# Axial attention: projection spread to three units a step, x loaded in four pieces

**Profile.** One profiled execution on the slowest core, in us unless ns is written; L12 is line 12 of the kernel. 1 busy time (PEld: TensorE's weight loads), 2 busy tenths in 40 slices (PEclk: granted clock), 3 DMA queues, 4 the chain that ended last, 5 costly groups with the idle time before them and its releaser, 6 DMA issues.

```text
span 2845.5 us, 60252 instructions
## 1 busy us (share of the span) xinstructions
PE 2618.0 (92%) x21504; PEld 2386.3 (84%) x21504; DVE 1454.9 (51%) x2443; ACT 807.8 (28%) x1921; POOL 533.4 (19%) x609
## 2 busy tenths in 40 slices
PE   8998999999999999999999899999999999999863
PEld 8997999879998899978989789987899979988531
DVE  2226444574445644466444754448444574446752
ACT  1225222342223422243222422225222342223310
POOL 0001121121211211122111211112121221212330
PEclk9999999999999999999999999999999999999986
DMA  6550799879997799987999779997899878996899
GB/s 217 166 162 30 259 326 329 279 246 315 318 327 265 248 323 320 310 274 251 331 322 316 255 258 322 319 310 246 284 326 332 292 246 311 314 321 228 307 380 393
DMA packets 284130, 809.36 MB, mean 284 GB/s; under 512 B 20992, under 2 KB 21632, under 8 KB 283904
## 3 DMA queue, kind: packets, MB, share of 16 engines
q1 hardware_dynamic: 148736, 537.66, 51.9%
q10 hardware_dynamic: 135168, 268.45, 30.6%
HBM read 537.59 MB, written 268.44 MB: 283 GB/s over the span
## 4 chain that ended last, share of the span: by engine, by line
PE 43%; DMA 25%; issue 21%; DVE 6%; POOL 2%; ACT 1%; SPq 1%; POOLq 0%; DVEq 0%; ACTq 0%
PE psum L389 26%; DMA out<-x 17%; PE psum L374 8%; DMA x<-x 6%; DVE x L704 4%; PE psum L409 2%; POOL pr L321 1%; PE psum L443 1%; PE psum L496 1%; DMA out<-QK 1%; POOL s_hl L297 1%; PE psum L477 1%; PE psum L436 1%; DVE S L777 1%; PE psum L399 1%
## 5 line engine op out<-in xcount | busy, mean ns | idle before, releaser
L389 PE MATMUL psum<-wqkv,x 128*128 128x192 f32 x8192 | 1422.8, 329 | 11.1 <-DMA x<-x 9.9
L389 PEld LDWEIGHTS psum<-wqkv,x 128*128 128x128 f32 x8192 | 1350.7, 191 | 42.5 <-issue 11.3
L704 DVE SCALAR_TENSOR_TENSOR x<-psum,bias_o,x 128x1024 f32<-128x1024 f32 x480 | 615.1, 1283 | 309.6 <-DMA x<-x 175.6
L732 DVE TENSOR_TENSOR QK<-psum,bias_qkv 128x256 f32 (+1 forms) x512 | 216.9, 424 | 778.7 <-PE psum L389 778.7
L374 PE MATMUL psum<-s_hl,wo_hi 128*128 128x512 f32 (+1 forms) x1024 | 472.7, 462 | 130.3 <-DVE x L704 101.7
L589 ACT ACTIVATE pt<-psum 128x128 f32<-128x128 f32 x512 | 141.8, 277 | 1218.4 <-DVE QK L732 1217.0
L374 PE MATMUL psum<-s_hl,wo_lo 128*128 128x512 f32 (+1 forms) x1024 | 417.8, 408 | 0.0
L374 PEld LDWEIGHTS psum<-s_hl,wo_hi 128*128 128x128 f32 x1024 | 200.9, 196 | 199.7 <-DVE x L704 126.2
L276 POOL TENSOR_TENSOR pr<-pr,rs 128x256 f32<-128x256 f32 x128 | 78.5, 613 | 1366.4 <-DVE rs L716 1366.4
L297 POOL TENSOR_TENSOR s_hl<-S_late,s_hl (+1 forms) x182 | 231.7, 1273 | 289.3 <-ACT s_hl L567 245.3
L374 PEld LDWEIGHTS psum<-s_hl,wo_lo 128*128 128x128 f32 x1024 | 202.3, 198 | 24.5
(11 more groups left out here) (40 smaller groups left out, 1743.9 us busy)
## 6 DMA issues: line engine op xcount, KB each, us to landing
x<-x ACTq DMA_DIRECT2D x256, 1024.0 KB, 7.6
x<-x SPq DMA_DIRECT2D x480, 512.0 KB, 6.3
out<-x SPq DMA_DIRECT2D x480, 512.0 KB, 6.9
QK<-x SPq DMA_DIRECT2D x32, 512.0 KB, 9.2
out<-QK SPq DMA_DIRECT2D x32, 512.0 KB, 8.8
wqkv<-wqkv_t SPq DMA_DIRECT2D x1, 384.0 KB, 7.1
V<-wo_t SPq DMA_DIRECT2D x2, 128.0 KB, 8.0
bias_qkv<-qkv_b SPq DMA_DIRECT2D x1, 64.0 KB, 7.0
```

The costliest lines, as they stand in the source:

```text
L389: last = nc.tensor.matmul(bank[p % 2][:, r * 3 * D:(r + 1) * 3 * D], x1[slot][:, k, at:at + W], wqkv[:, k, :], start=(k == 0), stop=(k == ...
L704: nc.vector.scalar_tensor_tensor(out=x_in, in0=ps.rearrange("p a n -> p (a n)"), scalar=bias_o[:, o:o + 1], in1=x_in, op0=ALU.add, op1=ALU ...
L732: nc.vector.tensor_tensor(QK[:, :, bass.ds(s * ROWS + 2 * p, 2), :], bank[p % 2][:, 0:6 * D].rearrange("p (r q d) -> p q r d", r=2, q=3)[: ...
```

**Old kernel.**

| what | before |
|---|---|
| median of three runs | 2846.99 us (2846.28 to 2849.72) |
| profiled execution | 2847.68 us, span 2845.5 us |
| TensorE matmul busy | 2618.0 us (92%) |
| VectorE / ScalarE / GpSimd busy | 51% / 28% / 19% |
| mean granted TensorE clock | 0.975 |
| DMA | 809.36 MB, 284 GB/s over the span |
| steps of one image, 1306 to 1566 us | TensorE busy 249.52 of 260 us, DMA share 0.89, 306 GB/s, clock 1.00 |
| middle of that image, 1566 to 1660 us | TensorE busy 83.36 of 94 us, DMA share 0.71, 241 GB/s |
| from 2690 us to the end | TensorE busy 79.78 of 156 us, DMA share 0.99, 387 GB/s |
| the projection's matmuls (L374) waiting for the add L704 from 2660 us on | 20.7 us |

**Computes.**

```python
qkv = jnp.einsum('bchw,oc->bohw', x, qkv_w) + qkv_b[None, :, None, None]
q, k, v = jnp.split(qkv, 3, axis=1)                 # 64 channels each
energy_h = jnp.einsum('bqhw,bkhw->bwqk', q, k)      # 64 x 64 for each column
attn_h = jax.nn.softmax(energy_h, axis=-1)
out_h = jnp.einsum('bwqk,bkhw->bqhw', attn_h, v)
energy_v = jnp.einsum('bqhw,bkhw->bhqk', q, k)      # 64 x 64 for each row
attn_v = jax.nn.softmax(energy_v, axis=-1)
out_v = jnp.einsum('bhqk,bkhw->bqhw', attn_v, v)
out = gamma * (out_h + out_v)
out = jnp.einsum('bchw,oc->bohw', out, out_w) + out_b[None, :, None, None]
return out + x
```

**Patch.** The projection's units are numbered through, and each step from the second on carries three of them, after its first three row pairs (`beside_of`); the last three of the 12 blocks' units go into the first three turns of the middle. The x for q, k, v has two tiles of a whole step each, in place of four half tiles, in the same memory. A step's x is loaded in four pieces, one per 128 input channels, with runs of 4 KB: the first two are issued after the last row pair of the step two before, the third and the fourth after the first and second row pair of the step before. TensorE waits for all four ahead of a step's first row pair. VectorE's loops over rounds, steps and middle are written out.

```diff
@@ -17,8 +17,6 @@
 ROWS = 8
 STEPS = H // ROWS
 PAIRS = ROWS // 2
-CHUNK = 4
-SLOTS = ROWS // CHUNK
 AHEAD = 2
 ROUND = 4
 BESIDE = 3
@@ -79,12 +77,11 @@
         S = sb("S", [P, H // 2, W])
         S_late = sb("S_late", [P, LATE * PAIRS, W])
 
-        x1 = [sb(f"x1_{i}", [P, KT, CHUNK * W]) for i in range(AHEAD * SLOTS)]
+        x1 = [sb(f"x1_{i}", [P, KT, ROWS * W]) for i in range(AHEAD)]
         x2 = [sb(f"x2_{o}", [P, ROWS * W]) for o in range(OC)]
 
         x_end = [[x2[o][:] for o in range(OC)],
-                 *[[x1[n * SLOTS + o // 2][:].rearrange("p k n -> p (k n)")[:, o % 2 * ROWS * W:(o % 2 + 1) * ROWS * W]
-                    for o in range(OC)] for n in range(AHEAD)]]
+                 *[[x1[n][:, o, :] for o in range(OC)] for n in range(AHEAD)]]
         x_end += [[QK[:].rearrange("p q r d -> p (q r d)")[:, (n * OC + o) * ROWS * W:(n * OC + o + 1) * ROWS * W]
                    for o in range(OC)] for n in range(SETS - 1 - AHEAD)]
 
@@ -114,7 +111,7 @@
         ident_ready = sem("ident_ready")
         consts_ready = sem("consts_ready")
 
-        x1_loaded = [sem(f"x1_loaded{i}") for i in range(AHEAD * SLOTS)]
+        x1_loaded = [sem(f"x1_loaded{i}") for i in range(AHEAD)]
         x2_loaded = [sem(f"x2_loaded{o}") for o in range(OC)]
         stored = [sem(f"stored{o}") for o in range(OC)]
         end_loaded = [x2_loaded] + [[sem(f"end_loaded{n}_{o}") for o in range(OC)] for n in range(1, SETS)]
@@ -174,6 +171,10 @@
 
             for one in sems:
                 engine.sem_inc(one, 1)
+
+        def beside_of(s):
+
+            return [divmod((s - 1) * BESIDE + n, OC) for n in range(BESIDE)] if s > 0 else []
 
         def late_units(i):
 
@@ -379,12 +380,12 @@
             def qkv(b, s, p):
 
                 t = b * STEPS + s
-                slot = s % AHEAD * SLOTS + 2 * p // CHUNK
-                if 2 * p % CHUNK == 0:
-                    pe.wait_ge(x1_loaded[slot], (b * (STEPS // AHEAD) + s // AHEAD + 1) * 16)
+                slot = s % AHEAD
+                if p == 0:
+                    pe.wait_ge(x1_loaded[slot], (b * (STEPS // AHEAD) + s // AHEAD + 1) * 16 * KT)
                 pe.wait_ge(v_kept, t * PAIRS + max(p - 1, 0) + 1)
                 for r in range(2):
-                    at = (2 * p % CHUNK + r) * W
+                    at = (2 * p + r) * W
                     for k in range(KT):
                         last = nc.tensor.matmul(bank[p % 2][:, r * 3 * D:(r + 1) * 3 * D],
                                                 x1[slot][:, k, at:at + W], wqkv[:, k, :],
@@ -423,8 +424,8 @@
                         exps_t(b, s - 1)
                     if lag and p == 3:
                         apply_rows(b, s - 1)
-                    if beside is not None:
-                        project(b - 1, beside, p)
+                    for unit, o in beside[p:p + 1]:
+                        project(b - 1, unit, o)
 
 
 
@@ -444,10 +445,6 @@
                                                 QK[:, 1, row, :], start=True, stop=True)
                 last.then_inc(ev_done, 1)
 
-            def round_of_steps(b, r):
-                for u in range(ROUND):
-                    step(b, r * ROUND + u, u > 0 or later(r), r * BESIDE + u - 1 if u > 0 else None)
-
             def energies(b, i, k):
 
                 g = i * 2 + k
@@ -500,6 +497,8 @@
                         exps_t(b, STEPS - 1)
                     if i == 2:
                         apply_rows(b, STEPS - 1)
+                    if second and i < BESIDE:
+                        project(b - 1, *beside_of(STEPS)[i])
                     if second and i in EARLY_AT:
                         project(b - 1, EARLY, EARLY_AT.index(i))
                 pe.wait_ge(ch_kept_dve, (b + 1) * (NCG // 2) + 1)
@@ -527,11 +526,11 @@
 
             def image(b, second):
                 if second:
-                    for r in range(STEPS // ROUND):
-                        round_of_steps(b, r)
+                    for s in range(STEPS):
+                        step(b, s, s > 0, beside_of(s))
                 else:
                     for s in range(STEPS):
-                        step(b, s, s > 0, None)
+                        step(b, s, s > 0, [])
                 middle(b, second)
 
             opened(pe, qkv_done, vt_done, ev_done, pv_done, ov_done, ch_done, eh_done, ph_done, *oh_done)
@@ -547,10 +546,9 @@
 
         @block.scalar
         def _(act):
-            def load_x1(b, s, even, h):
-
-                slot = even * SLOTS + h
-                act.dma_start(x1[slot][:], xk[b, :, :, bass.ds(s * (ROWS * W) + h * CHUNK * W, CHUNK * W)])\
+            def load_x1(b, s, slot, k):
+
+                act.dma_start(x1[slot][:, k, :], xk[b, :, k, bass.ds(s * (ROWS * W), ROWS * W)])\
                    .then_inc(x1_loaded[slot], 16)
 
             def high_parts(b, s, held, at, row_halves=(0, 1)):
@@ -580,7 +578,7 @@
                                          pt_ps[half, 0:2 * P].rearrange("p (m a d) -> p m a d", m=2, a=2),
                                          ACT.Copy).then_inc(bd_ready, 1)
 
-            def step(b, s, lag, split, following):
+            def step(b, s, lag, split, following, next1):
 
                 t = b * STEPS + s
                 act.wait_ge(vt_done, t + 1)
@@ -591,9 +589,11 @@
                                          ACT.Copy).then_inc(v_kept, 1)
                     if lag and p == 2:
                         diagonal(b, s - 1)
-                    if following and 2 * (p + 1) % CHUNK == 0:
-
-                        load_x1(*following, 2 * p // CHUNK)
+                    if next1 and p < 2:
+                        load_x1(*next1, p + 2)
+                    if following and p == PAIRS - 1:
+                        for k in range(2):
+                            load_x1(*following, k)
                     if split is not None and p == 1:
                         high_parts(b - 1, split, *source(split))
                 act.wait_ge(vt_done, t + 2)
@@ -656,7 +656,8 @@
                     s = r * ROUND + u
                     step(b, s, u > 0 or later(r), r * BESIDE + u if u < BESIDE else None,
                          (b, s + AHEAD, u % AHEAD) if u + AHEAD < ROUND else
-                         after and (after[0], after[1] + u + AHEAD - ROUND, u % AHEAD))
+                         after and (after[0], after[1] + u + AHEAD - ROUND, u % AHEAD),
+                         (b, s + 1, (u + 1) % AHEAD) if u + 1 < ROUND else after and (after[0], after[1], 0))
 
             def image(b, second, ahead):
                 after = (b + 1, 0) if ahead else None
@@ -670,12 +671,14 @@
                 else:
                     for s in range(STEPS):
                         step(b, s, s > 0, None, (b, s + AHEAD, s % AHEAD) if s + AHEAD < STEPS else
-                             (b + 1, s + AHEAD - STEPS, s % AHEAD))
+                             (b + 1, s + AHEAD - STEPS, s % AHEAD),
+                             (b, s + 1, (s + 1) % AHEAD) if s + 1 < STEPS else (b + 1, 0, 0))
                 middle(b, second)
 
-            for s in range(AHEAD):
-                for h in range(SLOTS):
-                    load_x1(0, s, s, h)
+            for k in range(KT):
+                load_x1(0, 0, 0, k)
+            for k in range(2):
+                load_x1(0, 1, 1, k)
             opened(act, v_kept, v_stored, v_exp, bd_ready, s_hi, ch_kept_act, h_exp, *pt_ready)
             act.wait_ge(weights_loaded, 16 * N_WEIGHTS)
             act.wait_ge(consts_ready, 3)
@@ -736,8 +739,8 @@
                         sums_rows(b, s - 1)
                     if lag and p == 3:
                         set_s(b, s - 1, kept)
-                    if beside is not None:
-                        add_x2(b - 1, beside, p)
+                    for unit, o in beside[p:p + 1]:
+                        add_x2(b - 1, unit, o)
 
                 dve.wait_ge(ev_done, t + 2)
                 nc.vector.tensor_reduce(mx[0][:], pairs(e_ps), axis=AX.X, op=ALU.max).then_inc(v_max, 1)
@@ -750,7 +753,7 @@
                     s = r * ROUND + u
 
                     kept = (b - 1) * KEPT + s - BESIDE if u > BESIDE or later(r) else None
-                    step(b, s, u > 0 or later(r), r * BESIDE + u - 1 if u > 0 else None, kept)
+                    step(b, s, u > 0 or later(r), beside_of(s), kept)
 
             def shifted(b, i, k):
                 n = b * GROUPS + i * 2 + k
@@ -796,18 +799,17 @@
                         add_x2(b - 1, s, o)
 
             def middle(b, second):
-                for q in (0, 2):
-                    channels(b, 0, q)
-                sums_rows(b, STEPS - 1)
-                for q in (0, 2):
-                    channels(b, 1, q)
-                set_s(b, STEPS - 1, b * KEPT if second else None)
-                for o, i0 in enumerate(EARLY_AT):
-                    with dve.Fori(i0 - 1, i0 + 1) as i:
-                        for q in (0, 2):
-                            channels(b, i, q)
-                    if second:
```

(20 more changed lines are left out.)

**Forecast.** The prediction took TensorE to bound the row steps of images 1 to 7, waiting mostly at the projection. From 2847 us it took 60 us, about three quarters of 81 us, forecasting 2787 us, range 2758 to 2826 us.

**Effect.** Faster: a run takes 3.6% less time than it did.

The changed kernel takes 2742.98 us (median of four, 2737.49 to 2745.85), the kernel before 2846.64 us beside it: the ratio is 0.9635, 95% interval 0.9613 to 0.9657. It is 103.7 us faster, past the lower end of the forecast, 2758 us. The profiled executions differ by 102.3 us of span, 2845.5 against 2743.2 us, and that is what is accounted for here.

What follows compares the result with a forecast made beforehand.

Steps and rivals of the forecast that it cites:

- what TensorE waited for: Row steps, images 1 to 7: TensorE waits mostly for the projection, whose VectorE add waits for its x tile; 81 us.
- an x tile has four thirds of the time: Row steps: three projection units per step, not four in three of four, give tiles some four thirds of the store-and-refill time.
- about three quarters of 81 us: Row steps, images 1 to 7: share of TensorE's wait before the projection that goes, 60 us, counted once for both remedies.
- the code written out on VectorE: VectorE's unrolled code: costs nothing visible, since VectorE is half idle; no size given.
- the margin of the fourth piece of x: Fourth load to step's end: 8.9 us, mostly fits, few waits; if 2.6 us margin is used up, 2915 us; slower 0.08.
- the longer runs: Loads of x for q, k, v: longer runs than 2 KB save an estimated 131 us of transfer time, mostly beside TensorE.

**Why the predicted gain was too small.**

The forecast was 2787 us, 60 us faster, with 2758 us as its lower end; measured were 2742.98 us, 103.7 us faster. The waits were the right mechanism; the term for them was too small, and a second gain was left out.

**Right: what TensorE waited for, and that spreading the projection takes it away.** The main cause of the gain is that the projection is spread to three units a step. The transfers that a step asks for then fit the DMA engines, the x tiles of the projection arrive in time, and TensorE has no gap in the steps any more: the steps of images 1 to 7 took 1635.2 us in place of 1738.4 us, 103.2 us less, of which 83.3 us are the waits and what hangs on them, and 19.9 us are work that moved into the middle. With the loads of x put back to two of 1 MB and the projection left spread, the kernel took 2749.04 us, and its steps 15.57 us as in the changed kernel. With the projection bunched again (four units in each of three steps out of four) and the new loads kept, it took 2795.05 us.

**Right in direction, too vague in mechanism: "an x tile has four thirds of the time".** The forecast held that a tile has a third more time to be stored and refilled. The bytes per step count, not the tile's time as such. Four units, each a load and a store of 512 KB, and 2 MB of x are 6.29 MB in a step of 16.50 us, 381 GB/s; in the third such step the kernel before moved 352 GB/s with the engines at 0.99. Three units are 5.24 MB in 15.57 us, 337 GB/s. With the projection bunched, the new loads kept and two of the four pieces cut so that a projecting step asked for 326 GB/s, the steps took 1655.1 us in place of 1703.0, without any wait.

The Trainium skill, "DMA: Bandwidth & Descriptors", section Specifications, gives about 358 GB/s as the HBM limit of a core, its half of a stack that two cores share. This one core is not held to it: the 352 GB/s at a share of 0.99 lie just below, but 360 GB/s in a bunched step with the new loads and 395 GB/s in the closing projection, in the last slice of the profile's page after, lie above. So here the measured rate of the stage decides.

**Wrong: "about three quarters of 81 us".** The forecast took the 81 us that TensorE waited before the projection's matmuls in seven images, and let three quarters of them, 60 us, go. Two errors lie in this term. First, the 81 us are not what the waits cost in the steps. The view of groups by line, kept apart by shape, has them before and after (busy, mean ns of one, idle before and its releaser):

```profile
L374 PE MATMUL psum<-s_hl,wo_hi 128*128 128x512 f32 x896 | 405.7, 453 | 83.8 <-DVE x L704 81.0
```

```profile
L375 PE MATMUL psum<-s_hl,wo_hi 128*128 128x512 f32 x896 | 405.1, 452 | 23.1 <-DVE x L707 20.4
```

By place in the timeline, 63.3 of the 81.0 us were in the steps and 17.7 in the middle; the middle's stayed (20.4 us after). But the steps held 83.3 us of excess: 1738.4 us before against 1655.1 us for the same work without waits (projection bunched, fewer bytes). So 20 us of it are listed nowhere as idle time.

About 12 of these 20 us are the clock. In six of the steps before, TensorE's granted clock fell to 0.50, the lower of its two levels (1.2 GHz), during or right after a wait of 2.5 to 3.5 us, for 23.9 us in all. After the change the steps have no wait and the clock stays at 1.00. One of the six steps, and matmuls of it at either clock:

```profile
2442.78:2463.55 20.77, 18.30 (x111) 16.79 (x111) 9.70 (x14) 2.88 (x9) 1.17 (x2) 0.92 0.94 318
```

```profile
2451.57 0.80 PE L374 MATMUL psum<-s_hl,wo_hi 128*128 128x512 f32 x1 [2.47 <-DVE x L704]
2452.16 0.63 PE L374 MATMUL psum<-s_hl,wo_lo 128*128 128x512 f32 x1
...
2457.65 0.39 PE L374 MATMUL psum<-s_hl,wo_lo 128*128 128x512 f32 x1
```

The step lists 2.47 us of idle time and is 4.27 us longer than the 16.50 us of a step without waits.

The other 8 us are about a quarter of a microsecond at each of some 30 waits. The records of successive matmuls overlap; at a wait the last record runs on alone and counts as busy. The step from 1354.99 to 1373.31 us, at a clock of 1.00, lists 1.53 us of idle time, 18.32 less 16.79, and is 1.82 us longer than its neighbours. The Trainium skill, "Perfetto Trace Analysis", section "Tensor Engine Instruction", says that a matmul's end in the profile is an estimate; no run here shows where a matmul really ended.

Second, the fraction of three quarters had no row behind it: no step of images 1 to 7 kept a wait, so all 83.3 us went, not 60.

**Wrong by omission: VectorE's order in the middle.** The forecast took the code written out on VectorE to cost nothing, and reckoned no gain from it. But that code also moves VectorE's copy of an image's last row block behind its copies of the third turn's transposed channels. That ends a wait of TensorE for these copies, 11.6 us listed in eight images. With the projection placed as before, the new order took 14.0 us from the transposes (187.6 to 173.6 us). With the old order put back alone in the changed kernel, the transposes took 7.7 us more, and the median was 2749.63 us; the units now in the middle cover the rest.

**Right: the margin of the fourth piece of x.** The forecast gave it 8.9 us to land and expected a few waits. It had 8.4 us and pieces landed in 5.6 us at the median; the matmuls of the steps never waited for it. With the projection bunched they waited for x 16 times, 13.3 us in all, right after the short step without projection: the margin holds because the projection is spread.

**Mis-sized: the longer runs.** The forecast expected runs of 4 KB in place of 2 KB to save 131 us of transfer time. That was not reached: the queue's share went from 30.6% of 2845.5 us to 28.9% of 2743.2 us, 871 to 793 us, 78 us. It lay beside TensorE, as said; with the projection spread and the old loads put back, the steps took only 1.2 us more.

The sum by spans: 83.3 us in the steps by waits and the lower clock after them, and 14.0 us by the order; 19.9 us of projection left the steps and 18.9 us came into the transposes, 1.0 us to the good; the columns are shorter by 4.3 and the closing by 1.4 us, which is within the scatter; the start and image 0's steps cost 2.0 us more. That makes 102.0 of 102.3 us.

**What to carry to other kernels.**

Read a bursty load from its worst stretch: divide what one step asks for by that step's time, and compare it with the rate at which the engines run full in that very stage; an average share of 0.89 hid a step that asked for 381 GB/s. To size a gain from waits on TensorE, compare the period of a disturbed step with that of an undisturbed one, and look at the granted clock: the listed idle time was 63.3 us here and the loss 83.3 us. And read a diff for the order of operations that it changes in passing: a copy moved by one place was worth 14.0 us with the projection bunched and 7.7 us with it spread.

**What the runs showed of the hardware that was not expected.**

The transfer rate at full engines depends on the stage: 352 GB/s in a step of the kernel before, with reads in runs of 2 KB among the transfers; 360 GB/s at 0.98 in a bunched step with all runs at 4 KB; up to 395 GB/s in the closing projection.

A wait of TensorE can cost more than its length: in six steps of the kernel before, the granted clock fell to 0.50 at a wait of 2.5 to 3.5 us, and about 12 us were lost so. Not every such wait did it: others of 2.5 to 2.9 us left the clock at 1.00.

Two remedies for the same wait did not add: the new loads took 35.4 us from the steps when alone and 1.2 us beside the spread projection.
